# The order of TensorE's work in one attention step: outputs between the two halves of the maxima, small jobs last

## The diff under test

In a step, TensorE's list held scores, both maxima, jobs, outputs. Now it holds scores, the first half's maximum, outputs, the second half's maximum, jobs. Three offsets move with it: x is normalized one step earlier (A_XN, the step of its reciprocal root on GpSimd), the query projection comes one step later (A_Q), and the split of the maxima on GpSimd two steps earlier (A_SPLIT).

```diff
-A_LOAD, A_CT, A_K, A_STATS, A_RSTD, A_XN, A_XT, A_Q, A_V = -51, -38, -35, -36, -35, -34, -32, -30, -26
+A_LOAD, A_CT, A_K, A_STATS, A_RSTD, A_XN, A_XT, A_Q, A_V = -51, -38, -35, -36, -35, -35, -32, -29, -26
 A_KEYS, A_QUERIES = -31, -27
 A_MAX = -16
-A_SPLIT, A_MT = A_MAX + 9, A_MAX + 12
+A_SPLIT, A_MT = A_MAX + 7, A_MAX + 12
...
                 if layer.step(g, 0) is not None:
                     scores(g)
-                for f in range(2):
-                    if m is not None:
-                        maximum(m, f)
+                if m is not None:
+                    maximum(m, 0)
+                if p is not None:
+                    outputs(p)
+                if m is not None:
+                    maximum(m, 1)
                 for name, u in layer.jobs(g):
                     job(name, u)
-                if p is not None:
-                    outputs(p)
```

## The program it belongs to

```python
x = x + _L0_xattn_ref(_layernorm(x), ctx, ctx, ...)   # softmax(q1 k1) - lam * softmax(q2 k2), times v1
x = x + _L0_ffn_ref(_layernorm(x), ...)               # top-2 of 8 experts
x = x + _L1_xattn_ref(_layernorm(x), ctx, ctx, ...)   # softmax(q k) times v
x = x + _L1_ffn_ref(_layernorm(x), ...)               # top-2 of 8 experts

scores = jnp.einsum('bhqd,bhkd->bhqk', Q, K) / scale
attn = jax.nn.softmax(scores, axis=-1)
out = jnp.einsum('bhqk,bhkd->bhqd', attn, V)
```

## Baseline

| what | before |
|---|---|
| device time, median of 3 | 1119.2 us (1118.7 to 1119.67) |
| profiled execution, time / span | 1119.23 / 1117.5 us |
| TensorE busy | 958.7 us (86%) |
| VectorE busy | 763.6 us (68%) |
| ScalarE busy | 615.4 us (55%) |
| GpSimd busy | 414.5 us (37%) |
| mean granted TensorE clock | 0.939 of full |
| chain that ended last | PE 56%, DVE 26%, issue 7%, DMA 4% |

### Its profile

How to read it: one execution, slowest core, us unless ns; L and a number is a source line. 1 busy time by engine, 2 the same in 40 slices (tenths; PEclk the granted TensorE clock), 3 DMA queues, 4 the chain that set the end, 5 groups by cost and what they waited for, 6 DMA issues and landing times.

```text
span 1117.5 us, 22719 instructions
## 1 busy us (share of the span) xinstructions
PE 958.7 (86%) x7545; PEld 440.2 (39%) x7545; DVE 763.6 (68%) x2058; ACT 615.4 (55%) x897; POOL 414.5 (37%) x674
## 2 busy tenths in 40 slices
PE   4799999999999999883999956899999995599992
PEld 2133333333333333261666632233333332366661
DVE  4878788878787888626444448778898975544444
ACT  2167776767777777771333331477777672233331
POOL 5245443444444442332222333224455435122221
PEclk9999999999999999986999985599999996799996
DMA  4155452323232212102111124122444200111114
GB/s 124 48 158 144 112 139 68 95 53 95 55 91 58 87 49 69 50 15 70 38 41 41 40 86 113 41 60 68 100 112 104 82 12 27 32 39 43 40 37 125
DMA packets 82468, 79.98 MB, mean 72 GB/s; under 512 B 10604, under 2 KB 74324, under 8 KB 82356
## 3 DMA queue, kind: packets, MB, share of 16 engines
q1 hardware_dynamic: 70948, 45.38, 15.6%
q0 software_dynamic: 11408, 33.15, 9.8%
HBM read 28.09 MB, written 21.60 MB: 44 GB/s over the span
## 4 chain that ended last, share of the span: by engine, by line
PE 56%; DVE 26%; issue 7%; DMA 4%; ACT 3%; POOL 2%; SPq 1%; ACTq 0%; DVEq 0%; POOLq 0%
DVE row_max L914 18%; PE ps L1381 13%; PE ps L698 10%; PE ps L712 10%; PE ps L686 6%; PE ps L1403 4%; PE ps L1392 3%; PE ps L625 2%; DVE x_all L544 2%; ACT s_act L1345 2%; PE ps L634 1%; DVE xn L977 1%; PE ps L631 1%; DMA stack<-max_rows 1%; POOL rows_in L1171 1%
## 5 line engine op out<-in xcount | busy, mean ns | idle before, releaser
L914 DVE TENSOR_REDUCE row_max<-ps 128x1 f32<-128x512 f32 x768 | 495.1, 683 | 111.0 <-PE ps L698 107.5
L808 ACT ACTIVATE probs<-ps 128x1024 f32<-128x1024 f32 x384 | 390.9, 1025 | 127.7 <-PE ps L686 122.8
L698 PE MATMUL ps<-stack 62*128 62x512 bf16 x768 | 239.4, 404 | 47.8 <-DVE row_max L914 41.5
L712 PE MATMUL ps<-probs,vpad 128*32 128x256 f32 x3072 | 249.5, 393 | 1.1 <-ACT outT L802 0.9
L1381 PE MATMUL ps<-w_exp,s_rowsT 128*128 x312 | 155.0, 620 | 6.2 <-ACT s_act L1345 3.0
L686 PE MATMUL ps<-stack 64*128 64x256 bf16 x1536 | 153.6, 278 | 3.8 <-DMA stack<-max_rows 3.8
L1316 POOL DMA_INDIRECT results<-s_out,s_place x78 | 74.9, 960 | 214.7 <-DVE s_dest L1539 198.5
L1339 ACT COPY s_hidT<-ps 128x512 f32<-128x512 f32 x78 | 45.7, 586 | 160.6 <-PE ps L1392 160.6
L698 PEld LDWEIGHTS ps<-stack 62*128 62x128 bf16 x768 | 62.9, 94 | 161.7 <-DVE row_max L914 128.1
L1527 DVE COPY s_out<-ps 128x128 f32<-128x128 f32 x78 | 22.8, 292 | 139.0 <-PE ps L1403 136.9
L686 PEld LDWEIGHTS ps<-stack 64*128 64x128 bf16 x1536 | 44.5, 94 | 163.2 <-issue 101.8
(11 more groups left out here) (199 smaller groups left out, 978.2 us busy)
## 6 DMA issues: line engine op xcount, KB each, us to landing
stack<-parts SPq DMA_DIRECT2D x96, 128.0 KB, 3.4
rows_in<-zero_rows POOLq DMA_DIRECT2D x21, 520.0 KB, 4.5
w_exp<-in_L_ffn_w_dram POOLq DMA_DIRECT2D x40, 256.0 KB, 3.6
stack<-parts SPq DMA_DIRECT2D x48, 192.0 KB, 3.6
stack<-parts SPq DMA_DIRECT2D x96, 64.0 KB, 2.6
s_rows<-rows_in SPq DMA_DIRECT2D x78, 65.0 KB, 1.8
ctx_sb<-in_ctx_dram SPq DMA_DIRECT2D x16, 256.0 KB, 2.9
w_exp<-results SPq DMA_DIRECT2D x32, 128.0 KB, 2.5
```

What stands on the lines that cost most here:

```text
L698: nc.tensor.matmul(maxs[f], rows[:, NK + t * P:NK + (t + 1) * P], rows[:, 0:NK], start=True, stop=True).then_inc(z["mx_ready"], 1)
L712: ins = nc.tensor.matmul(oacc[32 * i:32 * i + 32, col, :], vpad[:, col, pp, kt, i, :], probs[:, p % 4, i, :], start=(s == 0), stop=(s % 8 ...
L808: nc.scalar.activation(probs[:, g % 4], score[g % 2], ACT.Exp, scale=SCALE).then_inc(z["exp_done"], 1)
L914: nc.vector.tensor_reduce(row_max[:, c % 2, t, 4 * f + h:4 * f + h + 1], maxs[f], axis=AX.X, op=ALU.max, negate=True).then_inc(z["mx_taken ...
```

## Measured

The edit saved 1.4% of the run time.

| what | after |
|---|---|
| device time, median of 4 | 1102.74 us (1100.66 to 1103.11) |
| kernel before, runs on the same chip included | 1118.95 us (1115.69 to 1119.67, 4 runs) |
| after / before | 0.9857, 95% interval 0.9834 to 0.988 |
| profiled execution, time / span | 1102.39 / 1100.5 us |
| TensorE / VectorE / ScalarE busy | 980.6 / 774.3 / 612.8 us |

The account below looks back on a forecast made before the run. It took the handshake of TensorE and VectorE through two score buffers in the attention stages to set the pace. 27 us gained, less 2 to 3 us for late jobs and a GpSimd wait, gave 1095 us, range 1074 to 1117.

Parts of the forecast that it names:

- Outputs between the maxima: Attention steps: one score buffer refills while VectorE reduces the other, a step pair nearing 2.73 us from 2.87; 27 us gained.
- Steps with a long job: Attention steps: long jobs keep VectorE waiting as before, but the steps after them gain more; taken as about even.
- Normalizing x one step earlier: In its reciprocal root's step: VectorE waits for GpSimd once per batch; a loss, within 2 to 3 us including later jobs.
- The other two offsets: Query projection later, maxima split earlier: no gain forecast; the transposes of maxima, with the earlier split, should lose nothing.
- The rival: Late jobs delay ScalarE's copies, exponentials, then scores and reductions: about 0.5 us in some 100 job steps, 1142 us; slower, 0.16.

## Afterwards

### Why the prediction was right in direction and too large in size

The prediction said 1095 us (1074 to 1117), faster; measured were 1102.74 us against 1118.95, 16.2 us instead of the 24 that it worked out. The direction and the range held, but the sum had its two main terms from the wrong places: the order, which was to bring 27 us, brought none by itself, and pieces that were counted as a loss or as nothing brought the gain. That the total came out in the range is in part luck.

**The main cause.** The gain is that of the new order and the three retimed pieces together, and not of the order. With the new order alone the kernel took 1123.1 us, 0.4% slower than before; with the retimed pieces alone 1109.8 us, 9 us faster; with both 1102.7 us. So the retiming is worth 9 us in the old order and 20.4 us in the new one, and the order costs 4 us without it and gains 7 us with it. Of the 20.4 us, about 12 came from one piece, x normalized one step earlier (1123.1 to 1110.9 us, the latter between 1108.6 and 1115.5).

**Outputs between the maxima: 0.07 us in each of 384 steps, 27 us.** This is the step that failed. Its mechanism is real: TensorE's idle time for reductions fell from 41.5 to 12.7 us, VectorE's for maxima from 107.5 to 79.7. But the term left out what parting the maxima costs. Each half uses half of TensorE's rows, and two adjacent maxima of different halves run together when the second need not wait: 0.31 us for both. In the new order the second half's maximum runs beside the next scores only where no job stands between (153 of 384 steps by the trace); where a job follows, it stands alone for 0.31 us. The term was also read from two steps without a job and put on all 384, of which 207 hold a job by the program's offsets. With the reductions cut to half their columns, so that hardly anything waits, the old order took 1041.0 us and the new 1062.5, three retimed pieces included: 21.5 us, 0.19 to 0.32 us in three job steps looked at. In the full kernels TensorE's busy time rose by a like amount, from 958.7 to 980.6 us. Relief and price nearly cancel: a batch of the first layer took 55.27 us before and 55.37 with the new order alone.

**Steps with a long job: "about even" against the steps after them.** Wrong in detail, and the other half of the same miss. Job steps of some kinds got shorter (output projection 2.41 to 2.07 us, a stall gone), others longer (transposing the outputs 1.78 to 2.01). With the jobs put ahead of the second maximum, which gives it its neighbour back, job steps fell by another 0.3 us (1.79 to 1.48), but the steps behind them rose as much (1.17 to 1.55), and the kernel took 1103.6 us. TensorE and VectorE are both near their limit after the change (busy 118.78 and 106.48 of 120 us in the first layer), so time saved on one alone turned into waiting for the other.

**Normalizing x one step earlier: a loss, in "2 to 3 us off".** The sign was wrong. The wait for GpSimd's reciprocal root is hardly there (the root ends at 214.76 us, VectorE's reduction ahead of the operation at 214.80, and the operation starts at 214.79), and the move takes two operations out of a stretch in which GpSimd works on the keys: 0.60 us for the pair instead of 1.29, and a step of 1.25 us instead of 2.05. It gained about 12 us in the new order; whether by the shorter time or by the better place, beside the long projection of the keys, is not separated. The other two offsets, the later query projection and the earlier split of the maxima, gained another 8.2 us (1110.9 to 1102.7) where the prediction put nothing; which of the two is not separated.

**The rival: jobs behind the outputs reach ScalarE late and hold up its exponentials, 1142 us.** It did not come: ScalarE's idle time ahead of the exponentials fell from 122.8 us waiting for scores to 79.8.

### What to carry to other kernels

Before two adjacent matmuls are parted, look whether the timeline shows them as one line with the length of one: then they share the array, and moving one away cost its full time here (0.31 us) unless its new neighbour was on the other rows. When two engines are locked step by step and both are near 90% busy (here 93% and 84% in the first layer before), a new order can remove slack as well as waits, so small operations that cost nothing before can come to cost something (the step behind the normalizing of x, 1.11 us before and 2.05 in the new order alone) and may have to be retimed with it; test order and retiming separately, since here one without the other was worth -4 and +9 us, and both 16. A rising busy time of TensorE at the same number of matmuls and the same clock was a sign of lost overlap here, not of more work.

### What the runs showed of the hardware that was not expected

The same VectorE operation on 128x128 values had, in the new order, a median of 345 ns with x normalized one step earlier and of 752 in the old place, where GpSimd worked on 128x512 tiles in the same stretch. All 30 that overlapped a GpSimd operation in the old place ended 78 to 85 ns behind the end of one, so by the trace the extra time is a wait for GpSimd's operation to end. The profile after also shows a granted TensorE clock of 0.50 (1.2 of 2.4 GHz) from 40 to 60 us, around the first outputs (57.2 us), where the kernel before had 1.00; the four timed executions after lie within 0.25% of each other with mean clocks from 0.920 to 0.943, so it did not decide the result.
